# A four-layer graph network on one core: norm blocks interleaved with products, GpSimd's b2 sums moved forward, the general path tested first

**Profiler page.** How to read it: one execution, slowest core, us unless ns; L and a number is a source line. 1 busy time by engine, 2 the same in 40 slices (tenths; PEclk the granted TensorE clock), 3 DMA queues, 4 the chain that set the end, 5 groups by cost and what they waited for, 6 DMA issues and landing times.

```text
span 1421.5 us, 19798 instructions
## 1 busy us (share of the span) xinstructions
PE 1315.1 (93%) x8064; PEld 736.5 (52%) x8064; DVE 894.9 (63%) x1457; ACT 517.9 (36%) x882; POOL 386.7 (27%) x204
## 2 busy tenths in 40 slices
PE   5999979999999679998999999959998999999998
PEld 3556753332323255554454444545446777777775
DVE  6898867778787794003412243371119999999995
ACT  5117863444444340011001111161015666556664
POOL 0000000455555465563455553555200000000000
PEclk9999999999999979999999999979999999999999
DMA  7579999201101311102211113111618677777730
GB/s 212 197 228 322 334 336 313 51 3 2 3 3 2 88 12 2 3 2 89 61 3 2 2 2 105 3 3 20 178 52 194 156 179 170 175 173 181 175 83 23
DMA packets 103924, 147.07 MB, mean 103 GB/s; under 512 B 72984, under 2 KB 73614, under 8 KB 101296
## 3 DMA queue, kind: packets, MB, share of 16 engines
q1 hardware_dynamic: 32911, 144.35, 36.7%
q0 software_dynamic: 70720, 1.06, 5.0%
q10 hardware_dynamic: 195, 0.27, 0.1%
HBM read 86.24 MB, written 59.05 MB: 102 GB/s over the span
## 4 chain that ended last, share of the span: by engine, by line
DMA 52%; PE 23%; SPq 12%; issue 7%; DVE 3%; POOL 2%; ACT 1%; POOLq 0%; ACTq 0%; DVEq 0%
DMA edge_weights<-mem 50%; SPq L534 8%; PE ps L1565 7%; PE ps L1595 6%; PE ps L1580 5%; PE ps L1619 2%; PE ps L400 2%; SPq L1458 2%; DVE mem L610 1%; DMA x_saved<-mem 1%; ACT mem L1653 1%; POOL mem L1464 1%; POOL mem L1164 1%; PE ps L1609 1%; DVE mem L615 1%
## 5 line engine op out<-in xcount | busy, mean ns | idle before, releaser
L654 POOL DMA_INDIRECT edge_weights<-mem x170 | 361.4, 2126 | 616.2 <-DMA edge_weights<-mem 616.0
L400 PE MATMUL ps<-mem 128*128 128x417 f32 (+2 forms) x816 | 317.8, 549 | 5.5 <-DMA mem<-in_wk 2.2
L400 PEld LDWEIGHTS ps<-mem 128*128 128x128 f32 (+1 forms) x816 | 156.5, 193 | 153.4 <-issue 149.2
L469 PE MATMUL ps<-mem 125*128 125x417 bf16 (+1 forms) x1080 | 206.4, 353 | 6.3 <-DVE mem L1300 1.8
L1696 DVE SCALAR_TENSOR_TENSOR mem<-mem 125x1250 f32<-125x1250 f32 x80 | 194.9, 2444 | 12.1 <-ACT mem L1645 10.1
L469 PEld LDWEIGHTS ps<-mem 125*128 125x128 bf16 x1080 | 105.9, 98 | 107.1 <-issue 12.0
L1645 ACT ACTIVATE mem<-mem 125x1250 f32<-125x1250 f32 x80 | 107.5, 1344 | 124.6 <-DVE mem L1684 124.5
L999 ACT ACTIVATE mem<-ps 125x834 f32<-125x834 f32 (+1 forms) x120 | 98.3, 862 | 100.1 <-PE ps L894 100.1
L1053 DVE TENSOR_TENSOR mem<-mem 125x834 f32<-125x834 f32 (+1 forms) x120 | 123.4, 1028 | 4.1
L1565 PE MATMUL ps<-mem 64*125 64x417 f32 x480 | 112.3, 536 | 8.2 <-ACT mem L1653 5.3
L1684 DVE CUSTOM_DVE_ANT_0 mem<-ps,mem 125x1251 f32<-125x1251 f32 x80 | 113.6, 1459 | 9.3 <-PE ps L1565 9.2
(11 more groups left out here) (159 smaller groups left out, 1169.1 us busy)
## 6 DMA issues: line engine op xcount, KB each, us to landing
edge_weights<-mem SPq DMA_DIRECT2D x12, 4072.0 KB, 44.5
mem<-edge_weights SPq DMA_DIRECT2D x10, 4375.0 KB
mem<-edge_keys_row SPq DMA_DIRECT2D x10, 1062.5 KB, 5.6
mem<-edge_weights SPq DMA_DIRECT2D x10, 507.8 KB
mem<-in_x SPq DMA_DIRECT2D x10, 448.0 KB
edge_masks<-mem SPq DMA_DIRECT2D x10, 305.2 KB
mem<-edge_masks SPq DMA_DIRECT2D x10, 273.4 KB
edge_weights<-mem POOLq DMA_INDIRECT x170, 3.6
```

The source lines that it names most:

```text
L400: last = nc.tensor.matmul(bank(u)[:, 0:right.shape[-1]], left, right, start=(j == 0), stop=(j == len(pairs) - 1))
L469: last = nc.tensor.matmul(ps[:, u % 8, 0:cn], left, cpart(counts[:, i, c0:c0 + cn]), start=(n == 0 and i == 0), stop=(n == len(passes) - 1 ...
L654: pool.indirect_dma_start(table, bass.IndirectOffsetOnAxis(ap=widx[:, t:t + 1], axis=0), wsum[:, t, :], None, compute_op=ALU.add).then_inc ...
```

**Starting point.**

| what | value |
|---|---|
| time, median of 3 | 1428.55 us |
| the profiled execution: its own time | 1423.21 us |
| the profiled execution: its span | 1421.5 us |
| mean granted TensorE clock | 0.975 |
| PE (TensorE) busy | 1315.1 us, 93% |
| DVE (VectorE) busy | 894.9 us, 63% |
| ACT (ScalarE) busy | 517.9 us, 36% |
| POOL (GpSimd) busy | 386.7 us, 27% |
| scatters (L654), idle time of POOL before them | 616.2 us, waiting for the DMA of the one before |

**Computes.**

```python
def _layernorm(x, axis=-1, eps=1e-05):
    m = jnp.mean(x, axis=axis, keepdims=True)
    v = jnp.var(x, axis=axis, keepdims=True)
    return (x - m) / jnp.sqrt(v + eps)

h = jnp.maximum(_layernorm(x), 0.0)
x = x + L0(h)      # sparse attention over the edges, then a batch norm
h = jnp.maximum(_layernorm(x), 0.0)
x = x + L1(h)      # mean1 = mean of h over neighbours; z = relu(mean1 @ Wl1.T + h @ Wr1.T + b1)
                   # mean2 = mean of z over neighbours; mean2 @ Wl2.T + z @ Wr2.T + b2
h = jnp.maximum(_layernorm(x), 0.0)
x = x + L2(h)      # gcn: xw = h @ W.T, sums of dinv[row]*dinv[col]*xw[row], batch norm, gelu, + h
h = jnp.maximum(_layernorm(x), 0.0)
x = x + L3(h)      # q, k, v; softmax over the edges of q.k + edge_attr_8; weighted sum of v; Wo
```

**Change tried.** Three norm stages now share their time with products. In the first (`ln1`) TensorE does, after each turned block, that block's part of the first pass of the first gather (`beside`). In the x2 stage (`ln2`) it does the xw products of a block two turns behind (`follow`), and VectorE stores them; ScalarE has no part in these stores any longer, and xw and its rest swap their places (`hn`, `vn`). In the last norm stage (`ln3`) TensorE does the v products of a block in the same way, and the k products come after. The norm stages use two banks for the sums and two for the turned blocks, instead of four and four. GpSimd issues 62 scatters ahead of the b2 sums, and 108 after them. TensorE and ScalarE test for the general counting path first, so that the usual path is the Else branch.

```diff
-            def vector(dve):
+            def vector(dve, follow=None):
                 def inverse(i, part):
...
                         inverse(i - 1, 1)
+                    if follow and i >= ahead + 3:
+                        follow(dve, i - ahead - 3)
                 inverse(NB - 1, 0)
                 inverse(NB - 1, 1)
+                if follow:
+                    for i in range(NB - ahead - 3, NB):
+                        follow(dve, i)
...
-            def tensor(pe):
+            def tensor(pe, follow=None, beside=None):
                 def turn(i):
...
                     last.then_inc(turned, 1)
-                for i in range(NB + ahead):
+                for i in range(NB + ahead + 2):
                     if i < NB and produce:
                         produce(pe, i)
-                    if i >= ahead:
+                    if ahead <= i < NB + ahead:
                         turn(i - ahead)
+                        if beside:
+                            beside(pe, i - ahead)
+                    if follow and i >= ahead + 2:
+                        pe.wait_ge(stored, past + i - ahead - 1)
+                        follow(pe, i - ahead - 2)
...
-            def pe_(pe, many, packed=None):
+            def block_of_first_pass(pe, i):
+                for u in groups[0]:
+                    m, c0, cn = MC[u]
+                    nc.tensor.matmul(ps[:, u % 8, 0:cn], upper(source[:, i, m * 128:(m + 1) * 128]),
+                                     upper(counts[:, i, c0:c0 + cn]), start=(i == 0), stop=False)
+
+            def pe_(pe, many, packed=None, begun=False):
                 def run(count_parts):
...
                         for n, (part, cpart) in enumerate(passes):
+                            if begun and g == 0 and n == 0:
+                                continue
                             if g == 0 and part and cpart is upper:
...
                     store("d", u, ps[:, u % 8, :]).then_inc(done, 1)
-            return pe_, dve_, ready, done
+            return pe_, dve_, ready, done, block_of_first_pass
...
-        EARLY_SCATTERS = 90
+        EARLY_SCATTERS = 62
...
             found = pe.value_load(outside)
-            with pe.If(found < 1):
+            with pe.If(found >= 1):
+                count_everywhere(pe)
+            with pe.Else():
                 count_windows(pe)
-            with pe.Else():
-                count_everywhere(pe)
...
             found = act.value_load(outside)
-            with act.If(found < 1):
-                make_targets(act)
-            with act.Else():
+            with act.If(found >= 1):
                 for j in range(2, NB):
...
                     store_window(act, wd)
+            with act.Else():
+                make_targets(act)
         bn_scale = (view(s0 + 194, KT), view(s0 + 1040, KT))
...
-        def turned_block(source):
+        def turned_block(source, banks=4, first=0):
...
                 def produce(pe, i):
-                    if i >= 4:
-                        pe.wait_ge(emptied, i - 3)
+                    if i >= banks:
+                        pe.wait_ge(emptied, i - banks + 1)
                     for k in range(KT):
-                        last = nc.tensor.transpose(ps[0:B, i % 4, k * 128:(k + 1) * 128],
+                        last = nc.tensor.transpose(ps[0:B, first + i % banks, k * 128:(k + 1) * 128],
                                                    source[:, k, i * B:(i + 1) * B], ident)
...
-        def add_bank(ready, emptied, dest, other, reloaded=False):
+        def add_bank(ready, emptied, dest, other, reloaded=False, banks=4, first=0):
...
                 dve.wait_ge(ready, i + 1)
-                nc.vector.tensor_tensor(dest[:, i, :], ps[0:B, i % 4, :], other[:, i, :], ALU.add).then_inc(emptied, 1)
+                nc.vector.tensor_tensor(dest[:, i, :], ps[0:B, first + i % banks, :], other[:, i, :], ALU.add).then_inc(emptied, 1)
                 dve.wait_ge(emptied, i + 1)
...
         ln1_v, ln1_s, ln1_pe, ln1_done, h1_turned = norm_and_turn(
-            "ln1", xn, hn, add_bank(s_x1p, s_x1, xn, xld, reloaded=True), turned_block(aT)(s_x1p, s_x1))
+            "ln1", xn, hn, add_bank(s_x1p, s_x1, xn, xld, reloaded=True, banks=2, first=4),
+            turned_block(aT, banks=2, first=4)(s_x1p, s_x1), turn_banks=(6, 2))
         rest1 = [vn[:, i, :] for i in range(NB)]
...
             pe.wait_ge(s_bn0d, KT - 1)
-            ln1_pe(pe)
+            ln1_pe(pe, beside=g1[4])
             pe.wait_ge(s_x1, NB)
...
             found = pe.value_load(many[0:1, :], min_val=0, max_val=EDGES)
-            g1[0](pe, found, s_pack)
+            g1[0](pe, found, s_pack, begun=True)
...
         def produce_x2(pe, i):
-            if i >= 4:
-                pe.wait_ge(s_x2, i - 3)
+            if i >= 2:
+                pe.wait_ge(s_x2, i - 1)
             for j, (left, right) in enumerate(x2_units[i]):
-                last = nc.tensor.matmul(ps[0:B, i % 4, :], left, right, start=(j == 0), stop=(j == len(x2_units[i]) - 1))
+                last = nc.tensor.matmul(ps[0:B, i % 2, :], left, right, start=(j == 0), stop=(j == len(x2_units[i]) - 1))
             last.then_inc(s_x2p, 1)
...
         ln2_v, ln2_s, ln2_pe, _, h2_turned = norm_and_turn(
-            "ln2", xn, hn, add_bank(s_x2p, s_x2, xn, xn), produce_x2, ahead=2)
+            "ln2", xn, hn, add_bank(s_x2p, s_x2, xn, xn, banks=2), produce_x2, ahead=2, turn_banks=(2, 2))
...
         def store_scaled(e, u, bank):
-            if e == "a":
-                return nc.scalar.activation(vn[:, u, :], bank, ACT.Copy, scale=dinv[:, u:u + 1])
-            return nc.vector.tensor_scalar(vn[:, u, :], bank, dinv[:, u:u + 1], None, ALU.mult)
-
-        rest3 = [hn[:, i, :] for i in range(NB)]
-        sp3 = split("xw", vn, rest3)
-        xw = products("xw", natural_units((w[1], hT)), store_scaled, "ad", banks=4)
+            return nc.vector.tensor_scalar(hn[:, u, :], bank, dinv[:, u:u + 1], None, ALU.mult)
+
+        rest3 = [vn[:, i, :] for i in range(NB)]
+        sp3 = split("xw", hn, rest3)
+        xw = products("xw", natural_units((w[1], hT)), store_scaled, "d", banks=4, first_bank=4)
...
             pe.wait_ge(s_wr2, 16)
+            pe.wait_ge(s_w2, 16)
             pe.wait_ge(g2[3], 12)
-            ln2_pe(pe)
-            pe.wait_ge(s_w2, 16)
-            pe.wait_ge(s_x2, NB)
-            pe.wait_ge(*h2_turned)
-            xw[0](pe)
+            ln2_pe(pe, lambda pe, j: xw[0](pe, only=j))
...
             ln2_s(act)
-            xw[1](act)
...
             dve.wait_ge(s_b2add, NB)
-            ln2_v(dve)
-
...
-            xw_ready, xw_done = xw[4], xw[3]
+            ln2_v(dve, lambda dve, j: xw[2](dve, only=j))
+            dve.wait_ge(xw[3]["d"], NB)
             for u in range(NB):
-                if u % 2:
-                    dve.wait_ge(xw_ready, u + 1)
-                    store_scaled("d", u, ps[0:B, u % 4, :]).then_inc(xw_done["d"], 1)
-                dve.wait_ge(xw_done["d" if u % 2 else "a"], u // 2 + 1)
-                if u == 0:
-                    dve.wait_ge(*h2_turned)
                 sp3[0](dve, u)
+            dve.wait_ge(*h2_turned)
+            for u in range(NB):
                 sp3[1](dve, u)
...
-        g3 = gather("gcn", vn, rest3, sp3[2:], store_gcn)
+        g3 = gather("gcn", hn, rest3, sp3[2:], store_gcn)
         s_w3 = [sem(f"l3_w{j}_loaded") for j in range(3)]
...
         def gcn_tensor(pe):
-            pe.wait_ge(xw[3]["a"], NB // 2)
-            pe.wait_ge(xw[3]["d"], NB // 2)
+            pe.wait_ge(xw[3]["d"], NB)
             g3[0](pe, pe.value_load(many[0:1, :], min_val=0, max_val=EDGES))
...
         ln3_v, ln3_s, ln3_pe, ln3_done, h3_turned = norm_and_turn(
-            "ln3", xn, hn, add_bank(s_x3p, s_x3, xn, xn), turned_block(aT)(s_x3p, s_x3))
+            "ln3", xn, hn, add_bank(s_x3p, s_x3, xn, xn, banks=2), turned_block(aT, banks=2)(s_x3p, s_x3), turn_banks=(2, 2))
...
             pe.wait_ge(s_res, KT)
-            ln3_pe(pe)
-            for q in s_w3:
-                pe.wait_ge(q, 16)
+            pe.wait_ge(s_w3[2], 16)
+            ln3_pe(pe, lambda pe, j: v3[0](pe, only=j))
+            pe.wait_ge(s_w3[1], 16)
             pe.wait_ge(s_x3, NB)
...
             k3[0](pe)
-            v3[0](pe)
+            pe.wait_ge(s_w3[0], 16)
             for e, q in k3[3].items():
...
             nc.vector.tensor_scalar(bqs, par3s[:, 0, :], -SCALE, None, ALU.mult).then_inc(s_bq, 1)
-            ln3_v(dve)
+            dve.wait_ge(s_b3, 32)
+            ln3_v(dve, lambda dve, j: v3[2](dve, only=j))
             k3[2](dve)
-            dve.wait_ge(s_b3, 32)
-            v3[2](dve)
             dve.wait_ge(s_xs, 16 * NB)
```

**Effect.** Slower: a run takes 1.2% more time than it did.

The changed kernel takes 1446.0 us (median of four runs, 1444.41 to 1448.65), the kernel before on the same chip 1426.47 us (median of four): a ratio of 1.0124, 95% interval 1.0094 to 1.0154. It is slower by 1.2%, and outside the forecast range of 1418 to 1441 us.

A forecast was written before the change was run, and what follows sets the result against it. It took GpSimd's serial scatters and sums, then the DMA saving x, as the bound, level with TensorE. 1428.5 + 0.5 (scatters, net) + 1.5 (clock) = about 1430 us, range 1418 to 1441 us.

The forecast's parts named there:

- GpSimd's queue of scatters, not TensorE, decides the end: Before the q stores: 170 scatters, the sums and the save of x set the end; TensorE's earlier gain becomes waiting.
- About 20 us of gain on TensorE: TensorE before 1038 us: gather pass 4 us net, x2 stage some 6, last norm block 8, tested branch 2.
- GpSimd would wait some 6 us, and the sums would end near 534: After scatter 62, done about 517 us: GpSimd waits for the first norm's last turned block, perhaps at 523 us.
- 3.96 us for each scatter, and three scatters more against a 10.5 us group of sums (1.5 us): Behind the b2 sums: 108 scatters at 3.96 us follow, instead of 105 and a 10.5 us group of sums.
- The terms -10.5 - 2 + 12: Net shift of the last scatter's end from moving the sums, put within -2 to +6 us; entered as +0.5 us.
- 2 to 4 us for a lower clock behind the wait: The 22.65 us of TensorE products behind the save: lower granted clock after about 20 us idle, 2 to 4 us more.
- The strongest way to the other side: GpSimd's scatters finish earlier, as sums take the place where traffic slowed scatters and mask saves move: 12 us saved, 1416 us.

**Why the prediction was wrong.**

The main cause of the 1.2% is where the ten b2 sums (x + b2, one for each block of rows) now stand in GpSimd's queue. GpSimd's 170 scatters run strictly one after another and, with the save of x behind them, set when q may be stored. Behind 62 scatters the sums had to wait 12.66 us for a norm stage that the interleaving and the new order of the branch had made end later, and then took 18.62 us instead of 11.27 us. With 90 scatters ahead of the sums and all else of the change kept, the kernel took 1433.11 us, 1.0017 of before (0.9997 to 1.0037); the full change is at 1.0124.

Point by point:

- **That GpSimd's queue of scatters, not TensorE, decides the end, and that TensorE's gain before it is lost**: right. The last scatter went out 19.3 us later, the first store of q came 20.2 us later, and the time grew by 19.5 us. With 40 scatters left out of both kernels the change was worth 27.6 us (1427.87 to 1400.28 us); with all of them TensorE stood still for 42.05 us.
- **About 20 us of gain on TensorE, from products between the turns (18 us) and the branch (2 us)**: the number came out, by luck. TensorE was through with the four units of q products ahead of the save 21.1 us earlier (1017.5 against 1038.6 us). But with only the sums moved forward in the kernel before, it already got there at 1028.5 us: 10.0 us come from the sums, which the prediction did not count on TensorE at all. VectorE makes the masks behind the sums, and the copies that TensorE needs behind the masks. With the sums back behind 90 scatters and all else of the change kept, TensorE waited 14.08 us there and gained only 4.5 us (1034.1 us). On top of the forward sums, the interleaving and the branch bring 11.0 us. The branch itself had the wrong sign: TensorE stood still for 6.06 us behind it. With the old order of the test that gap was gone, the first norm stage began 3.4 us earlier, and TensorE was at the same point at 1014.0 us.
- **"GpSimd would wait some 6 us, and the sums would end near 534"**: this is the step that failed. They ended at 547.4 us. The prediction had the last turned block of the first norm stage at 523 us; it came at 528.6 us, 2.7 us of that from the later start of the stage. The stage took 28.7 us instead of 21.3 us, since TensorE, VectorE and ScalarE waited for one another in a ring that holds the store of a turned block, the gather products and the next block of x: 2.57 us for one block, where before one came every 1.59 us. Whether the two banks or the added products weigh more in it was not tried. The sums were priced at their old 10.5 us, taken where VectorE was idle. Here they ran beside VectorE's split, and took 18.62 us. With 66 scatters ahead the wait was gone, the sums took 11.28 us, and the time was 1434.73 us, 1.0030 of before.
- **3.96 us for each scatter, and three scatters more against a 10.5 us group of sums (1.5 us)**: from the end of the sums to the last scatter it took 461.1 us, against 453.8 us from the scatter at 535.63 us on in the kernel before with its sums: 7.4 us of the 19.3 us. The pace of the undisturbed scatters was right (3.95 us). But the old group of sums took only 8.8 us of the queue, since the scatter ahead of it landed while the sums ran, and some 4 us more went into scatters that need 5.5 us or more. The terms -10.5 - 2 + 12 add up to -0.5 us, where the sum used +0.5; that changes nothing.
- **2 to 4 us for a lower clock behind the wait**: right, though TensorE stood still for 42 us and not for 20 us. The granted clock was 0.50 (the 1.2 GHz level) in 1059 to 1062 us, behind that idle time, and 1.00 (2.4 GHz) from 1064 us on; the same 64 products took 24.70 us instead of 22.65 us.
- **The strongest way to the other side**, scatters that finish earlier since the sums take the place of a stretched one: the stretched scatter did go, and gave back 6.6 us, but the scatters did not finish earlier. In the kernel before with only the sums moved behind 62 scatters, where GpSimd did not wait at all, the time rose by 0.6% (1439.01 against 1430.7 us).

What the traces show of the stretched sums fits in part the Trainium skill, "SBUF — State Buffer", section "Who interferes with whom": a VectorE instruction with two inputs in SBUF contends with a GpSimd instruction that reads SBUF, and the port pair that they share is an exclusive lock. In the kernel before with the sums moved, both sides paid: ten sums took 15.21 us instead of 11.27 us, and ten VectorE operations 12.58 us instead of 6.29 us. In the changed kernel it went beyond a wait for one instruction: one sum took 9.20 us and ended only behind all ten VectorE operations (6.31 us together) and the next one. That the ports are the cause, no run here shows by itself.

For the branch, "Runtime: NRT & Kernel Launch", section "Instruction fetch mechanics", in the Trainium skill says that a taken branch to a target outside the fetched window waits for a fetch. The 6.06 us gap that went with the order of the test agrees; that it was a fetch, no run here shows by itself. The mean busy share of the DMA engines was 1.06 from 105 to 125 us (1.04 before, where there was no gap); whether that made it longer was not tried.

**What to carry to other kernels.**

When the busiest engine and a serial queue of another engine end level, work taken off the first alone is worth nothing, and a wait put into the second is paid for almost in full: here four scatters in the place of a 12.66 us wait gave back 10.1 us of the queue. Before a step is moved in an in-order queue, look when what it waits for will be done *after* the change, and what runs beside it there; in this kernel four places later was enough. Look also at who waits for the step: moving the sums forward freed 10 us on TensorE, by way of VectorE's masks. To see what a change is worth without such a queue, shorten the queue in both kernels.

**What the runs showed of the hardware that was not expected.**

- Beside VectorE's ten `tensor_tensor` operations with a bf16 result (6.3 us together), GpSimd's issue of an indirect DMA took 8.4 to 10.4 us instead of 1.99 us, in four profiled executions, and ended 1.9 us after VectorE's next operation. At another place of the changed kernel no operation followed the ten at once: there the issue took 7.37 us and ended 1.8 us after them. Beside the ten with an f32 result just before, an issue took 2.37 us.
- Sums on GpSimd and the split on VectorE can hold up each other in two ways. In three profiled executions one sum of the ten took 9.20 us while VectorE kept its pace (6.31 us for ten); in one, each sum took 1.55 us and VectorE's ten took 12.58 us. In the three the sums began 1.3 us before the operations with a bf16 result, in the one 5.1 us before. Whether that moment decides it was not tried.
- The scatters themselves are not equally fast in all executions: those with under 5.5 us from one issue to the next took 4.00 us in the mean in one, 4.08 us in another, of another kernel, which over 170 is some 13 us. The kernel before ranged from 1423.6 to 1438.0 us on one chip; that the scatters' pace makes this range is likely, but not shown.
